# A four-layer graph kernel: row sums carried in the last column of the operand, matrix loads issued by two engines

**Profiler page.** How to read it: one execution, slowest core, us unless ns; L and a number is a source line. 1 busy time by engine, 2 the same in 40 slices (tenths; PEclk the granted TensorE clock), 3 DMA queues, 4 the chain that set the end, 5 groups by cost and what they waited for, 6 DMA issues and landing times.

```text
span 3405.7 us, 37111 instructions
## 1 busy us (share of the span) xinstructions
PE 3226.4 (95%) x14316; PEld 2388.4 (70%) x14316; DVE 3068.7 (90%) x2614; ACT 2328.3 (68%) x1561; POOL 16.3 (0%) x39
## 2 busy tenths in 40 slices
PE   6999899999989999999998999988989999999998
PEld 5877677777767888778886788766767555555554
DVE  6778888999999988999889999988899899999997
ACT  4666456555467766877777766755566688888886
POOL 1000000000000000000000000000000000000000
PEclk9999999999999999999999999978888999999999
DMA  9888577677679999999999999967789999999996
GB/s 334 316 309 312 210 286 294 245 275 270 243 286 370 398 374 377 390 390 387 378 377 374 360 376 370 383 258 286 289 347 354 371 363 384 384 387 386 387 387 241
DMA packets 159837, 1150.26 MB, mean 338 GB/s; under 512 B 17968, under 2 KB 18160, under 8 KB 20336
## 3 DMA queue, kind: packets, MB, share of 16 engines
q1 hardware_dynamic: 156672, 1140.92, 86.5%
q0 software_dynamic: 544, 2.66, 0.4%
q10 hardware_dynamic: 2448, 4.33, 0.4%
HBM read 1145.74 MB, written 2.10 MB: 337 GB/s over the span
## 4 chain that ended last, share of the span: by engine, by line
PE 66%; DVE 27%; DMA 3%; issue 2%; ACT 2%; ACTq 0%; DVEq 0%
PE ACC L801 25%; DVE lo L562 16%; PE ACC L817 14%; PE ACC L926 13%; DVE GS L556 4%; PE PSF L940 3%; PE PST L940 3%; DMA raw<-in_at 2%; ACT hi L399 1%; PE PSF L890 1%; PE PSF L891 1%; PE PSF L883 1%; DVE SV L668 1%; PE PST L831 1%; PE PST L857 1%
## 5 line engine op out<-in xcount | busy, mean ns | idle before, releaser
L399 ACT CAST hi<-raw 128x2048 fp32r<-128x2048 f32 x832 | 1586.0, 1913 | 828.1 <-PE ACC L801 610.9
L562 DVE TENSOR_TENSOR lo<-raw,hi 128x2048 fp32r<-128x2048 f32 x832 | 1883.3, 2288 | 182.7 <-ACT hi L399 175.6
L801 PE MATMUL ACC<-hi,T 128*128 128x512 f32 x5568 | 1447.2, 398 | 33.5 <-POOL T L388 11.0
L801 PEld LDWEIGHTS ACC<-hi,T 128*128 128x128 f32 x5568 | 1060.2, 192 | 279.4 <-issue 45.8
L817 PE MATMUL ACC<-lo,T 128*128 128x512 f32 x3200 | 892.1, 401 | 100.9 <-DVE lo L562 99.6
L817 PEld LDWEIGHTS ACC<-lo,T 128*128 128x128 f32 x3200 | 606.9, 192 | 270.2 <-DVE lo L562 144.9
L405 ACT ACTIVATE Wf<-ACC,w_bias 128x1024 fp32r<-128x1024 f32 x512 | 569.2, 1115 | 138.3 <-PE ACC L926 138.1
L577 DVE SCALAR_TENSOR_TENSOR M<-raw,M 128x512 bf16<-128x512 f32 x1008 | 629.7, 685 | 36.3 <-PE ACC L926 23.7
L926 PE MATMUL ACC<-M,rank_b 128*128 128x512 bf16 x2032 | 528.9, 382 | 5.8 <-DVE M L577 2.1
L926 PEld LDWEIGHTS ACC<-M,rank_b 128*128 128x128 bf16 x2032 | 159.1, 98 | 264.2 <-issue 126.4
L940 PE MATMUL PST<-Wf,S 128*128 128x512 f32 x512 | 209.6, 490 | 0.0
(11 more groups left out here) (142 smaller groups left out, 1247.5 us busy)
## 6 DMA issues: line engine op xcount, KB each, us to landing
raw<-in_at SPq DMA_DIRECT2D x1088, 1024.0 KB, 6.0
O<-in_x_rows ACTq DMA_DIRECT2D x8, 256.0 KB, 35.7
SV<-in_x_cols POOLq DMA_DIRECT2D x1, 2048.0 KB, 27.9
out<-O ACTq DMA_DIRECT2D x8, 256.0 KB, 2.4
bias<-in_bias_rows ACTq DMA_DIRECT2D x1, 128.0 KB, 10.8
l1w_sb<-in_l_w POOLq DMA_DIRECT2D x2, 64.0 KB, 8.1
rank_f<-in_rank_mats POOLq DMA_DIRECT2D x1, 128.0 KB, 10.0
w_sb<-in_w POOLq DMA_DIRECT2D x2, 64.0 KB, 11.5
```

What stands on the lines that cost most here:

```text
L399: nc.scalar.copy(hi[:, c % NH], raw[:, c % NR]).then_inc(hi_done, 1)
L562: tt(lo[:, c % NR], raw[:, c % NR], hi[:, c % NH].bitcast(f32), ALU.subtract).then_inc(lo_done, 1)
L801: ins = mm(acc[:, part], w, hi[:, p.c % NH, s, part], start=opens and s == 0 and i == 0, stop=False)
```

**Starting point.**

| | us |
|---|---|
| median of 3 runs | 3405.94 (3402.93 to 3409.38) |
| the profiled execution, its time | 3407.66 |
| its span | 3405.7 |
| PE busy | 3226.4 (95%) |
| DVE busy | 3068.7 (90%) |
| ACT busy | 2328.3 (68%) |
| matrix loads, DMA time as a share of 16 engines' span | 86.5% |
| mean granted PE clock | 0.962 |

**Computes.**

```python
def _layernorm(x, axis=-1, eps=1e-5):
    m = jnp.mean(x, axis=axis, keepdims=True)
    v = jnp.var(x, axis=axis, keepdims=True)
    return (x - m) / jnp.sqrt(v + eps)

# layer 0
h = jnp.tanh(jnp.concatenate([X, tcol], axis=1) @ W1 + b1)
u_intra = h @ W2 + b2
XB = X @ B.T
u_comm = Wt @ XB - jnp.sum(Wt, axis=1, keepdims=True) * XB        # Wt is adj
# layer 1 (K = 3)
T_prev = x; out = T_prev @ weights[0]
T_curr = L_tilde @ x; out = out + T_curr @ weights[1]             # L_tilde is adj
for k in range(2, K + 1):
    T_next = 2.0 * (L_tilde @ T_curr) - T_prev
    out = out + T_next @ weights[k]
    T_prev, T_curr = (T_curr, T_next)
# layer 2
deg = jnp.clip(jnp.sum(adj, axis=1, keepdims=True) + 1.0, 1.0, None)
z = jnp.concatenate([X, (adj @ X + X) / deg], axis=1) @ W + b
out = jax.nn.relu(z); out = out / jnp.maximum(jnp.linalg.norm(out, axis=1, keepdims=True), L2_EPS)
# layer 3
support = input @ weight
mask = (adj != 0).astype(support.dtype)
rank = jnp.cumsum(mask, axis=1); deg = rank[:, -1:]
k = jnp.minimum(deg, float(MAX_NEIGH)); pos = rank - (deg - k)
out = (mask * jnp.where(pos > 0, DECAY ** (k - pos), 0.0)) @ support + bias
```

**Change tried.** The second half of the operand that the first layer leaves behind for the P blocks keeps a column of ones as its last feature (column 63); `write_v` writes only the first 63. The product then carries the row sums in that column for the P blocks too, and the feature left out is restored by a product with `drop`, mixed into the weights `comb2`: after a layer norm the features of a row sum to zero. `GS`, `ones_st`, `flush` and the products and additions that belong to them go. The accumulators of sweep 1 take turns like those of the other sweeps. Of the matrix loads SP issues the even pairs and ACT the odd ones, three pairs ahead of the pair that it has just rounded in the sweeps and eight in the last stage; `x_rows` goes from ACT to SP, one block ahead of its pairs. The bias of layer 2 becomes a row of the operand `l2w_sb`. In sweep 5 `l3w`, `s_hi` and `s_lo` are placed two or three pairs later.

```diff
-    GS, GS_at = place("GS", [P, BLK], f32)
-    ST = [place(f"ST{b}", [P, Q, 2, D], f32r, byte)[0] for b, byte in enumerate((UT_at, GS_at))]
-    TX, _ = place("TX", [D, BLK], f32, GS_at)
+    ST1, GS_at = place("ST1", [P, Q, 2, D], f32r)
+    ST = [place("ST0", [P, Q, 2, D], f32r, UT_at)[0], ST1]
+    TX, _ = place("TX", [D + 1, BLK], f32, GS_at)
...
     sq, _ = place("sq", [P, Q, D], f32, hT_at + 4 * Q * D)
     xo, _ = place("xo", [P, Q, D], f32, hT_at + 8 * Q * D)
     l1w_sb, _ = place("l1w_sb", [P, 4, D], f32, hT_at)
     rank_f, _ = place("rank_f", [P, 2, P], f32, hT_at + 16 * D)
+    drop_sb, _ = place("drop_sb", [D, P], f32, hT_at + 16 * D + 8 * P)
+    pre, _ = place("pre", [D, 2 * D], f32, hT_at + 16 * D + 12 * P)
     w1_sb, _ = place("w1_sb", [D, HID], f32)
     w2_sb, _ = place("w2_sb", [P, HC, D], f32)
     bt_sb, _ = place("bt_sb", [D, D], f32)
...
-    ones_st, _ = place("ones_st", [P, P], f32r)
+    both, _ = place("both", [P, D], f32)
     rank_b, _ = place("rank_b", [P, 2, P], bf16)
...
@@ -170,11 +172,8 @@
     turn = 0
     for k in range(1, 6):
         for kind, r, blocks in sweep_groups(k, NB):
-            if k == 1:
-                acc_of[k, kind, r] = 0 if kind == "P" or r == 0 else 1
-            else:
-                acc_of[k, kind, r] = turn % 2
-                turn += 1
+            acc_of[k, kind, r] = turn % 2
+            turn += 1
             for J in blocks:
                 for pr in range(NP):
                     pairs.append(Pair(len(pairs), k, r, kind, block_of(k, r, NB), J, pr,
@@ -198,6 +197,9 @@
         at_c[engine].setdefault(c, []).append((step, k, r))
 
     due("DVE", 8, "consts", 1, 0)
+    due("PE", 12, "mix", 1, 0)
+    due("DVE", 16, "mixed", 1, 0)
+    due("DVE", group_end[4, "D", 1], "one", 4, 0)
     for b in range(1, NB):
         due("DVE", (b - 1) * NP, "t_init", 0, b)
     for r in range(NB):
...
@@ -213,16 +215,18 @@
             if r < NB - 1:
                 due("DVE", c + 2, "diag", k, r)
             due("ACT", c + 3, "diag", k, r)
-        if k == 1 and kind == "P" and r >= 3:
-            due("ACT", c + 3, "early", k, r)
-            due("PE", c + 2, "flush", k, r)
+        if k == 1 and c != row_end[k, r]:
+            due("ACT", c + 3, "ut", k, r)
+            if kind == "P":
+                due("ACT", c + 3, "keep", k, r)
         if c != row_end[k, r]:
             continue
         if k == 1:
-            due("ACT", c + 2, "ut", k, r)
-            if r:
+            if r == 0:
+                due("ACT", c + 2, "ut", k, r)
+            else:
                 due("DVE", c + 2, "ut", k, r)
-            if 0 < r < 3:
+            if kind == "P":
                 due("ACT", c + 2, "keep", k, r)
             due("PE", c + 3, "comb", k, r)
             due("DVE", c + 6, "fin_a", k, r)
...
-            due("PE", c + 14, "l3w", k, r)
-            due("ACT", c + 17, "s_hi", k, r)
-            due("DVE", c + 17, "s_lo", k, r)
+            due("PE", c + 16, "l3w", k, r)
+            due("ACT", c + 20, "s_hi", k, r)
+            due("DVE", c + 19, "s_lo", k, r)
         else:
             due("DVE", c - 3, "whole", k, r)
...
@@ -334,34 +336,37 @@
         holder[acc_of[key]] = key
 
 
-    def pe_sums(p):
-        return () if p.k > 1 or p.kind == "S" or p.pr < 2 else (0,)
-
-    def dve_sums(p):
-        return () if p.k > 1 or p.kind == "S" else (0, 1) if p.pr < 2 else (1,)
-
-
     rank_banks = (ACC[1 - last_acc][:], ACC[last_acc][:])
     out_acc = (PST, PSF_flat)
+
+    def load(eng, c):
+
+        if c < n_pairs:
+            I, J, pr = pairs[c].I, pairs[c].J, pairs[c].pr
+        else:
+            I, o = divmod(c - n_pairs, NB * NP)
+            J, pr = divmod(NB * NP - 1 - o, NP)
+        s, before = c % NR, c - NR
+        if 0 <= before < n_pairs:
+            eng.wait_ge(pair_done, before + 1)
+        elif before >= n_pairs:
+            eng.wait_ge(half[0], 2 * (before - n_pairs) + 2)
+            eng.wait_ge(half[1], 2 * (before - n_pairs) + 2)
+        eng.dma_start(raw[:, s], at[(I * NB + J) * NP + pr].rearrange(
+            "p (s i) -> p s i", s=2)).then_inc(raw_in[s], 16)
 
     with nc.Block() as block:
 
         @block.sync
         def _(sp):
             for c in range(n_all):
-                if c < n_pairs:
-                    I, J, pr = pairs[c].I, pairs[c].J, pairs[c].pr
-                else:
-                    I, o = divmod(c - n_pairs, NB * NP)
-                    J, pr = divmod(NB * NP - 1 - o, NP)
-                s, before = c % NR, c - NR
-                if 0 <= before < n_pairs:
-                    sp.wait_ge(pair_done, before + 1)
-                elif before >= n_pairs:
-                    sp.wait_ge(half[0], 2 * (before - n_pairs) + 2)
-                    sp.wait_ge(half[1], 2 * (before - n_pairs) + 2)
-                sp.dma_start(raw[:, s], at[(I * NB + J) * NP + pr].rearrange(
-                    "p (s i) -> p s i", s=2)).then_inc(raw_in[s], 16)
+                if c < NB * NP and c % NP == 0:
+                    g = gs(pairs[c].J)
+                    sp.dma_start(O[:, g], x_rows[:, g]).then_inc(c_x[c // NP], 16)
+                    if c == 0:
+                        sp.dma_start(bias[:], bias_rows).then_inc(c_bias, 16)
+                if c % 2 == 0:
+                    load(sp, c)
 
         @block.gpsimd
...
-            for dst, src in ((w1_sb[:], w1), (w2_sb[:], w2), (l2w_sb[:], l2_w), (l3w_sb[:], l3_w)):
+            pool.dma_start(drop_sb[:], drop).then_inc(c_rest, 16)
+            for dst, src in ((w1_sb[:], w1), (w2_sb[:], w2), (l2w_sb[0:D], l2_w), (l3w_sb[:], l3_w),
+                             (l2w_sb[D:D + 1, 0:D], bias_rows[0:1, 2, :])):
                 pool.dma_start(dst, src).then_inc(c_w, 16)
             pool.dma_start(SV[0:D, :], x_cols).then_inc(c_xc, 16)
-            nc.gpsimd.memset(ones_st[:, ph(0)].bitcast(f32), 0.0)
-            nc.gpsimd.memset(ones_st[:, ph(1)].bitcast(f32), 1.0)
             nc.gpsimd.memset(pick1[:], 0.0).then_inc(pool_chain, 1)
             pool.wait_ge(pool_chain, 1)
-            nc.gpsimd.memset(pick1[D:D + 1, D:D + 1], 1.0).then_inc(pool_chain, 1)
+            nc.gpsimd.memset(l2w_sb[D:D + 1, D:2 * D], 0.0).then_inc(pool_chain, 1)
             pool.wait_ge(pool_chain, 2)
             for b in range(NB):
                 g = gs(block_of(1, b, NB))
...
-                    act.wait_ge(w_done, r)
-                    nc.scalar.copy(UT[u, :], acc[u, :]).then_inc(ut_act, 1)
                 elif what == "ut":
-                    part = slice(0, P) if r < 3 else v
-                    if 0 < r < 3:
-                        act.wait_ge(gs_used, r)
-                    else:
-                        act.wait_ge(pair_done, group_end[k, "S", r] + 1)
+
+                    kind = "S" if r < 3 else "P"
+                    act.wait_ge(pair_done, group_end[k, kind, r] + 1)
                     if r:
                         act.wait_ge(w_done, r)
-                    nc.scalar.copy(UT[part, :], ACC[acc_of[k, "S", r]][part, :]).then_inc(ut_act, 1)
+                    nc.scalar.copy(UT[:], ACC[acc_of[k, kind, r]][:]).then_inc(ut_act, 1)
                 elif what == "keep":
                     if k == 1:
                         act.wait_ge(pair_done, group_end[k, "P", r] + 1)
...
-                        act.wait_ge(const_ready, 1)
+                        act.wait_ge(mix_done, 1)
...
@@ -476,15 +473,19 @@
                 elif what == "ot":
                     evacuate_out(r)
 
-            for b in range(NB):
-                g = gs(block_of(1, b, NB))
-                act.dma_start(O[:, g], x_rows[:, g]).then_inc(c_x[b], 16)
-                if b == 0:
-                    act.dma_start(bias[:], bias_rows).then_inc(c_bias, 16)
+            for c in range(1, NR, 2):
+                load(act, c)
+            loaded = NR
             for c in range(n_all):
+
+                ahead = min(n_all - 1, c + 3 if c < n_pairs else c + 8)
                 if c < n_pairs:
                     split_hi(c)
-                else:
+                while loaded <= ahead:
+                    if loaded % 2:
+                        load(act, loaded)
+                    loaded += 1
+                if c >= n_pairs:
                     weights(2 * (c - n_pairs))
                     weights(2 * (c - n_pairs) + 1)
...
+                dve.wait_ge(c_rest, 16 * 8)
                 dve.wait_ge(pool_ready, 1)
                 link(tt(hb_sb[:, 0, :], hb_sb[:, 0, :], hb_sb[:, 2, :], ALU.mult))
                 tt(hb_sb[:, 0, :], hb_sb[:, 0, :], hb_sb[:, 1, :], ALU.add)
                 copy(rank_b[:], rank_f[:])
                 copy(pick1[a0, 0:D], bt_sb[:])
+                copy(pick1[a1, D:D + 1], eye[a1, P - 1:P])
                 tt(w02[:], l1w_sb[a0, 0, :], l1w_sb[a0, 2, :], ALU.subtract)
-                copy(comb2[a0, 0:D], eye[a0, 0:D])
-                copy(comb2[a1, 0:D], eye[a1, D:2 * D])
-                tt(comb2[:, D:2 * D], l1w_sb[:, 1, :], l1w_sb[:, 3, :], ALU.subtract)
```

(137 more changed lines are left out.)

**Effect.** New time over old: 0.9553, so faster.

The kernel after takes 3252.24 us (median, 3250.75 to 3258.07) against 3405.11 us in the same job, 152.9 us less; the ratio is 0.9553, with a 95% interval of 0.9536 to 0.9569. The profiled execution of after has a span of 3248.9 us.

A forecast was written before the change was run, and what follows sets the result against it. Sweep 1 was taken as bound by PE, with DVE close behind; 3406 less 85 (PE products), 20 (PE's waits for lo) and 3 (start and layer 2 bias) gave about 3298, predicted as 3300 us, range 3262 to 3348.

The forecast's parts named there:

- Sweep 1 is bound by PE, DVE close behind: Sweep 1, 600 to 700 us: PE sets the limit, busy 93.64 of 100 us, with DVE close behind at 96.70.
- 85 us of PE work: P blocks of sweep 1: removed sum products, 72 us, and flush products, 13 us, come off PE's path.
- 20 us for what DVE loses: Sweep 1's P part: of about 28 us that PE waits for lo, 20 come back as DVE loses 161 additions.
- The sum for sweep 1, 105 us: Sweep 1: the forecast gain from 85 us of PE work and 20 us of PE's waits for lo.
- The bias of layer 2 and the start give perhaps 3 us: Start of the kernel and bias of layer 2: together perhaps 3 us gained.
- Nothing for ACT's issues and the second queue: Matrix loads: ACT's 544 issues fit its idle time (105 against 203.4 us in sweeps 2 to 4); later loads, two queues count nothing.
- the strongest way to the other side: ACT's issues lie on the path or odd loads come late: over 108 us back, 3420 us or more; chance of slower 0.06.

**Why the kernel became faster, and by more than was forecast.**

**The main cause.** In sweep 1 the blocks whose row sums were made apart were limited by DVE. With DVE's additions alone put back into the new kernel, and PE doing none of the work for sums, it took 3365.99 us, 114 us more than the 3252.24 of the new kernel; with PE's sum products alone put back it took 3303.16 us, 51 us more. A pair there cost DVE 2.29 us for the rest `lo` and 1.80 us on average for the sums, while PE, once DVE is relieved, gets through one in 3.36 us with all the small steps of the row. Because the two shares run beside each other, they do not add: 55 and 112 us of sweep 1 each alone, 133 us for the whole change. (The 133 us also hold the `flush`, the accumulators' new order and the second issuer of loads; the first two were not run by themselves.)

**"Sweep 1 is bound by PE, DVE close behind": wrong, and the first step that failed.** It was read from a window of 100 us with PE busy 93.64 us and DVE 96.70 us. Of these, 88 us lay in blocks with sums apart, so the window itself showed DVE as the fuller engine; the other 12 us, in which PE is full, blurred it. Separated, the blocks with sums apart have DVE busy 120.61 of 123 us in row 7, the others have PE busy 36 of 36 us and DVE 29.04 in row 5. The prediction took 85 us of PE work as the main term and 20 us for what DVE loses, read from PE's waits for `lo`. The runs turn that round: sweep 1 behind its first row took 865.5 us before, 844.4 with PE's share gone and DVE's still there, and 787.5 with DVE's share and the `flush` gone and PE's other products still there. PE's share alone was worth 21 us, DVE's alone 78 us with the `flush` in it. PE's waits could not price DVE's share, as PE's own sum products filled the time: 22.3 us of waiting before, 67.3 us once they were gone. The sum for sweep 1, 105 us, came out 28 us too small against the 133 measured in the traces.

**What the clock gave back was left out.** In rows 1 to 7 of sweep 1 PE's clock was granted at 1.2 GHz for 68.3 us before and for 20.5 us after; with DVE's additions back it was 78.5 us, with PE waiting 67.3 us for `lo`, and with only PE's products back it was 30.7 us. The waits and the low clock came and went together in these runs. The Trainium skill, "TensorE: Matmul & The Clock Gate", section "HAM oscillation — how this bites in real kernels", puts the price of a stretch at the lower clock at half its length; by that page 48 us less would be an estimate of 24 us. No run here separates this from the waits themselves, and where DVE sets the pace a slower PE need not cost that much.

**"The bias of layer 2 and the start give perhaps 3 us": wrong, and the larger miss; sweep 5 gave 37 us.** Two small edits act on the same place, the products that combine the features of a row in layer 2. Over seven rows they took 66.4 us before and take 26.0 us now, and 10.2 us of waiting ahead of them are gone.

First, the order: before, the product of the support step (the last layer's input times its weights) stood directly ahead of them on PE and used the same accumulator, so PE waited 3.1 to 3.9 us for DVE at three rows, 10.2 us in all. With that placing back the kernel took 3275.53 us, 23 us more: 11.3 us of waits, and in the three rows that waited the products ran with the clock at 1.2 GHz, 7.1 us a row in place of 3.7 to 3.8. The Trainium skill, "TensorE: Matmul & The Clock Gate", says in its section "What's actually happening" that the default state is throttled and that activity releases it; the low clock behind these waits fits that. The price here, 3.3 of 7.1 us, agrees with the half that the Trainium skill states on that page under "HAM oscillation — how this bites in real kernels".

Second, the bias as a 65th row: with products over 64 rows the kernel took 3285.43 us with DVE's addition and 3287.49 us without it, 33 and 35 us more, 28 to 30 of them in sweep 5 and 6 to 7 in the last stage, where the eighth row is combined. The main part is not the clock: with the clock at its upper level, four products, two over 64 rows and two over 128, take 0.78 us, and 0.45 us when the first two run over 65 rows. That is an estimated 18 of the 29 us by which the seven rows grew. The other 11 us are the clock, which was low for 117 us of sweep 5 in place of 49 and fell inside a gapless run of these products. Why products over 64 rows beside products over 128 are slower, and why the clock falls in them, is left open. Both edits undone together, on the new kernel, were not tried.

**"Nothing for ACT's issues and the second queue": wrong, they cost 28 us.** With all loads on SP the kernel took 3224.02 us. The issue itself is cheap, 0.33 us, not the 0.57 us that the prediction took from transfers of another shape; but the argument compared ACT's idle time over long stretches with the sum of the issues, and left out that ACT is in order. A load must wait for its buffer, and everything behind it on ACT waits too: in the last stage ACT stood 19.8 us, in 49 pieces, behind DVE, PE then stood 12.9 us for an exponential, and with SP as the only issuer the stage was 16 us shorter. Sweep 5 was 13 us shorter, with ACT's waits for data at 28.5 us in place of 54.6. That made it 50 us shorter than before the change, which is what the products and the waits ahead of them lost (40.4 and 10.2 us); with the loads on two engines 37 of these are left. Whether the late issue or the splitting over two queues did the harm in the sweeps was not separated. The matrix did not come faster by two queues: in the same 1200 us of sweeps 2 to 4 it came at 375 GB/s with two and at 376 with one. That agrees with the Trainium skill, "DMA: Bandwidth & Descriptors", section "Issuing engines are not separate DMA queues", by which transfers of all issuing engines run on the same 16 DMA engines and a second issuer saves only time on the sequencer; SP had that time to spare, as before the change it stood 2973 of 3406 us waiting for buffers.

**What was right.** The direction; that the issues on ACT would not eat up the gain, which was the strongest way to the other side; that sweeps 2 to 4, for which it had no term, hardly moved (1203.7 to 1209.2 us); and that the start brings next to nothing (row 0: 119.2 to 118.0 us).

**The account.** Sweep 1 gave 134 us, sweep 5 37 us; sweeps 2 to 4 and the last stage gave 14 us back. That is 157 us between the two profiled executions and 153 between the medians. Against the forecast of 108 us, sweep 1 gave 29 us more and sweep 5 34 us more, and 14 us went back. Either of the two misses alone would have left the time inside the stated range; it took both. That the loads gave time back, for which the prediction had no term, hid part of them by luck.

**What to carry to other kernels.**

Where a stage alternates between two kinds of work, cut the windows along the kinds before naming the engine that limits it, and take the fuller engine seriously: 97% beside 94% was DVE setting the pace in most of the window. The time that one engine waits for another does not tell what the other's work is worth while both carry work that will go. Put a removed piece of work back on one engine at a time: the pieces overlap and do not add. Do not give an engine with timed work, such as ACT, transfers that must wait for a buffer, when an idle engine can wait for them; and where an edit changes the shape of small products or which wait stands ahead of them, read the distance from start to start and the granted clock there.

**What was not expected of the hardware.**

Float32 products on PE that alternate between 64 and 128 rows took 0.78 us for four with the granted clock at its upper level; with 65 rows in place of 64 four took 0.45 us. The granted clock also fell to 1.2 GHz in the middle of the gapless runs over 64 rows and did so far less in the same stage with 65: 117 to 124 us of low clock in sweep 5 against 49 us. Together this was worth 33 to 35 us of the kernel's time.
